# Low half of the second part of the up weights on all 128 partitions, and a full-tile fifth matmul in the up projection

### What does this kernel compute?

```python
tokens = layernorm(hidden).reshape(-1, 192)
probs = softmax(tokens @ router_w)
topw, topi = top_k(probs, 2)                     # 8 experts, 2 per token
gates = scatter(topw / topw.sum(-1), topi)
h = silu(einsum('td,edf->etf', tokens, w1))      # w1: 8 x 192 x 768, the up projection
y = einsum('etf,efd->etd', h, w2)                # the down projection
out = residual + einsum('te,etd->td', gates, y)
```

### Which lines change?

The tile of the low halves of B's weights gets 128 partitions instead of 64. GpSimd's subtraction fills all of them; the staged weights and `upB_hi` hold the 64 rows twice already, so the low halves stand twice as well. The fifth matmul then takes all of `xB` and all of `upB_lo`. It adds the product low*low, which was left out before. The number of matmuls, their columns and the number of loads from memory stay as they were.

```diff
@@ split_up, GpSimd, attention stage
-                    nc.gpsimd.tensor_tensor(upB_lo[:, c], up[0:LO, u, 1], upB_hi[0:LO, c].bitcast(f32), SUB).then_inc(split, 1)
+                    nc.gpsimd.tensor_tensor(upB_lo[:, c], up[:, u, 1], upB_hi[:, c].bitcast(f32), SUB).then_inc(split, 1)
@@ up, TensorE, expert stage
                         parts = ((xA_hi[:, u], upA_hi), (xA_hi[:, u], upA_lo), (xA_lo[:, u], upA_hi),
-                                 (xB[:, u], upB_hi), (xB[0:LO, u], upB_lo))
+                                 (xB[:, u], upB_hi), (xB[:, u], upB_lo))
@@ the tiles
         upA_hi, upA_lo, upB_hi, upB_lo = (sb(name, [p, EXP * FF], f32r) for name, p in (
-            ("upA_hi", P), ("upA_lo", P), ("upB_hi", P), ("upB_lo", LO)))
+            ("upA_hi", P), ("upA_lo", P), ("upB_hi", P), ("upB_lo", P)))
```

### What does the profiler show before the change?

The page is one execution under the profiler, slowest core; times in us unless marked ns, Lnnn a source line. Parts: engine busy times, 40 slices in busy tenths (PEclk is TensorE's granted clock), DMA queues, the critical chain, the costliest instruction groups (busy, mean ns, idle before and its releaser), DMA issues. The chain is left out here.

```text
span 780.8 us, 12667 instructions
## 1 busy us (share of the span) xinstructions
PE 665.2 (85%) x3284; PEld 514.4 (66%) x3285; DVE 426.0 (55%) x1258; ACT 222.8 (29%) x502; POOL 222.4 (28%) x235
## 2 busy tenths in 40 slices
PE   5488799887789999997659455999999999999994
PEld 2376466564567777774449354788887878788883
DVE  3697566555166877777256672353444444443541
ACT  0112333125332444440045141223232322223230
POOL 7100000002777300000000062345454444445442
PEclk9799999978666999997555576999999999999998
DMA  8632600001322000000024600122222222222210
GB/s 195 149 102 72 177 0 0 1 0 46 99 84 81 21 2 1 0 0 0 1 74 154 249 0 16 25 36 35 36 35 35 36 30 39 31 40 33 36 25 0
DMA packets 28368, 38.95 MB, mean 50 GB/s; under 512 B 6416, under 2 KB 24802, under 8 KB 28090
## 3 DMA queue, kind: packets, MB, share of 16 engines
q1 hardware_dynamic: 17592, 27.59, 12.2%
q0 software_dynamic: 10752, 11.08, 9.1%
HBM read 28.07 MB, written 9.76 MB: 48 GB/s over the span
## 5 line engine op out<-in xcount | busy, mean ns | idle before, releaser
L1552 POOL DMA_INDIRECT out_h<-exp_ys,exp_into x52 | 82.6, 1589 | 140.6 <-DVE exp_ys L1633 140.6
L1695 PE MATMUL ps<-down_w,exp_hT 128*128 x624 | 110.2, 326 | 1.1 <-DVE exp_hT L1622 1.1
L1586 ACT ACTIVATE exp_hs<-ps 128x768 f32<-128x768 f32 x52 | 42.2, 812 | 209.0 <-PE ps L1676 209.0
L1695 PEld LDWEIGHTS ps<-down_w,exp_hT 128*128 128x128 f32 x624 | 100.2, 190 | 1.5 <-issue 1.5
L1609 DVE COPY exp_meta<-exp_xs 128x1 f32<-128x1 f32 x52 | 8.0, 154 | 158.5 <-ACT exp_xg L1579 158.5
L1543 POOL DMA_INDIRECT exp_xs<-table,exp_row x52 | 51.5, 990 | 28.8 <-issue 14.9
L1622 DVE COPY exp_hT<-ps 128x768 f32<-128x768 f32 x52 | 49.3, 948 | 0.3 <-PE ps L1686 0.2
L1676 PE MATMUL ps<-all_upA_hi,exp_xA_hi 128*128 x104 | 46.7, 449 | 2.6 <-DVE exp_xB L1616 2.6
L1676 PE MATMUL ps<-all_upB_lo,exp_xB 64*128 x104 | 45.8, 441 | 0.0
L1043 PE MATMUL ps<-att_wall_hi,ttt_xt_hi 128*128 128x192 f32 (+1 forms) x144 | 39.8, 360 | 6.2 <-issue 6.2
L1686 PE MATMUL ps<-all_ident,exp_hs 128*128 128x128 f32 x312 | 43.3, 276 | 0.3 <-ACT exp_hs L1586 0.3
(11 more groups left out here) (359 smaller groups left out, 1438.3 us busy)
## 6 DMA issues: line engine op xcount, KB each, us to landing
down_w<-in_fw SPq DMA_DIRECT2D x1, 4608.0 KB, 14.3
image_winb<-in_win SPq DMA_DIRECT2D x8, 480.0 KB, 4.2
image_w5s<-in_w SPq DMA_DIRECT2D x5, 720.0 KB, 13.5
ttt_up<-in_fw SPq DMA_DIRECT2D x16, 192.0 KB, 2.4
ttt_up<-in_fw SPq DMA_DIRECT2D x32, 96.0 KB, 2.5
table<-route_xs SPq DMA_DIRECT2D x8, 289.5 KB, 3.1
out_h<-all_h SPq DMA_DIRECT2D x16, 96.0 KB
text_later<-early_tok SPq DMA_DIRECT2D x1, 1323.0 KB
```

The lines of the kernel that those rows point to most:

```text
L1552: pool.indirect_dma_start(out=acc, out_offset=bass.IndirectOffsetOnAxis(ap=into[:, u:u + 1], axis=0), in_=ys[:, u], in_offset=None, comput ...
L1586: nc.scalar.activation(hs[:, u].rearrange("p (b f) -> p b f", b=2), psb[:, 1024 * u:1024 * u + 1024].rearrange("p (b f) -> p b f", b=2)[:, ...
L1695: last = nc.tensor.matmul(psb[:, YC:YC + DM], hT[:, u, c], down_w[:, ds(e, 1), c].rearrange("p a d -> p (a d)"), start=(c == 0), stop=(c = ...
```

### How fast was the old version?

| | |
|---|---|
| time of the kernel before, median of 3 runs | 796.25 us (788.51 to 798.73) |
| span of the profiled execution, first to last instruction | 780.8 us |
| mean granted TensorE clock over the span | 0.883 |
| granted TensorE clock from 600 to 640 us, in the expert stage | 1.00 |
| PE (TensorE matmul) busy | 665.2 us (85%) |
| PEld (TensorE weight load) busy | 514.4 us (66%) |
| DVE (VectorE) busy | 426.0 us (55%) |
| ACT (ScalarE) busy | 222.8 us (29%) |
| POOL (GpSimd) busy | 222.4 us (28%) |
| share of the span in the chain that ended last, L1676 (up projection) | 17% |
| the same, L1695 (down projection) | 13% |

### What happened to the run time?

New time over old: 0.967, so faster.

The changed kernel takes 765.34 us (median of 5 runs, 756.8 to 777.21), the kernel before 791.34 us (5 runs, 788.51 to 798.73). The ratio is 0.967 with a 95% interval of 0.962 to 0.973, so the change saves some 26 us. Some executions are slow ones, at a lower granted clock; the ratios are formed without them, and as the profiled execution of the changed kernel is one of them (span 775.1 us, mean clock 0.853, where the profile before has 780.8 us and 0.883), the two profiles are compared in the expert stage from 530 to 740 us, where both have a clock of 1.00.

The account below looks back on a forecast made before the run. TensorE's matmuls were taken to bound the expert stage. Gap savings of 0.17 twice, 0.185, 0.115 and 0.11 us were summed as 0.58 us per slot, 30 us over 52 slots, for 766 us, range 758 to 776.

Parts of the forecast that it names:

- the changes of TensorE's row tile: Up projection, expert stage: changing between 64-row and full tiles costs the overlap of weight loads, both into and out of it.
- TensorE alone set the pace: Expert stage: in a later slot of 5.49 us the chain of waits holds nothing but TensorE's matmuls.
- the last gap: Last up matmul into the float32 transpose: falls from 0.37 to about 0.26 us, saving 0.11 us per slot.
- the chain through Silu, the copies of x and VectorE's split: Between up projections: ends 0.13 us before the next one starts, so does not depend on the shortened part.
- 52 slots of 0.58 us: Expert stage: the shortened gaps of the up projection save 0.58 us per slot, 30 us over 52 slots.
- Filling 128 partitions: GpSimd's subtraction: 128 instead of 64 partitions take the same time, 996 and 990 ns.
- the way to no gain: Granted clock falls to 0.9 over some 260 us, giving back 29 us, ending about 795 us; within 2%: chance 0.08.
- GpSimd's store: Expert stage: waits for VectorE's result, not an earlier store; its 3.6 us landing still fits a 4.9 us slot.

### Why was the prediction right, and where its sum was off?

The time came out as forecast, 765.34 us where 766 us was said, and so did the direction and the place of the cost, the changes of TensorE's row tile. But the prediction had TensorE alone set the pace, which failed, one term of its sum was too small, and part of the agreement is luck.

**The cause of the gain.** The kernel spent the time on changes of TensorE's row tile, not on the fifth matmul's work. The prediction read this from TensorE's timeline: full-tile matmuls start 0.17 to 0.18 us apart, but it takes 0.26 us from one into the 64-row matmul, 0.36 us out of it and 0.29 us behind that, and the weight loads at both changes come late, while those between equal tiles run ahead of their matmul:

```profile
598.15 0.18 PEld L1676 LDWEIGHTS ps<-all_upB_lo,exp_xB 64*128 64x128 f32 x1 [0.24 <-issue]
598.52 0.19 PEld L1676 LDWEIGHTS ps<-all_upA_hi,exp_xA_hi 128*128 128x128 f32 x1 [0.18 <-issue]
598.63 0.19 PEld L1676 LDWEIGHTS ps<-all_upA_lo,exp_xA_hi 128*128 128x128 f32 x1
```

This was right. With all ten matmuls on full tiles, the starts behind the second are 0.17 to 0.18 us apart, and the up projection takes 1.85 us in place of 2.52. With the two 64-row matmuls put side by side in the kernel before, the up projection took 2.24 us, the slot 5.31, and the kernel 776.26 us against 790.99. Each excursion from full tiles to the 64-row tile and back costs 0.085 + 0.185 + 0.115 = 0.385 us over the steady pace with one 64-row matmul in it, and 0.38 us with two of them side by side, so the 64-row matmul's own work is not what costs. More than two in a row were not tried. Fewer rows by themselves do not open the gap either: in the attention stage of the kernel before, at a clock of 1.00, pairs of 65-row and pairs of 128-row float32 matmuls take turns, and each pair starts 0.33 us behind the last, 0.165 us per matmul:

```profile
290.22 0.49 PE L1117 MATMUL ps<-att_pT_lo,ttt_rt_lo 65*128 65x192 f32 x2
290.55 0.49 PE L1116 MATMUL ps<-att_pT_hi,ttt_rt_hi 128*128 128x192 f32 x2
290.88 0.49 PE L1117 MATMUL ps<-att_pT_lo,ttt_rt_lo 65*128 65x192 f32 x2
```

The Trainium skill, "TensorEngine Tiling (Array Packing)", Key Properties, says that changing the tiling mode drains the TensorE. The trace agrees for the change between 64 and 128 rows: the weight loads at both changes stand idle (0.24 us into, 0.18 us out of) while those between equal tiles run ahead.

**A term too small: the last gap.** The prediction let the step from the last up matmul to the float32 transpose fall from 0.37 to 0.26 us, since the change of type stays; no row had shown that 0.26 us. It fell to 0.17 us (591.43 to 591.60): going from float32r to float32 costs nothing when the row tile stays. The step behind it fell too, from 0.16 us (599.79 to 599.95) to 0.11 us (591.60 to 591.71), and the sum had no term for that. To the start of the transposes TensorE saves 0.67 us per slot, to the start of the down projection 0.72 us (2.79, from 597.27 to 600.06, to 2.07, from 589.75 to 591.82), not 0.58.

**A step that failed: TensorE did not set the pace alone, and the other chain had no slack and did not keep its length.** The prediction said that TensorE's matmuls set the pace, and that the chain through Silu, the copies of x and VectorE's split ends 0.13 us before the next up projection and does not depend on the part that is shortened. Those 0.13 us are the handover from the end of VectorE's last write to the start of the matmul, not slack. In the changed kernel, where TensorE waits for exactly this, the step is the same, about 0.14 us in the steady slots of both kernels (the 0.13 and 0.15 us below come from rounded lines). So the chain through VectorE already ran without a gap in the kernel before. The profile showed no wait there, because the modelled end of the last transpose (602.01 + 0.82 = 602.83) lies behind the start of the up projection (602.76). The lines of the kernel before:

```profile
597.27 0.44 PE L1676 MATMUL ps<-all_upA_hi,exp_xA_hi 128*128 x1
...
599.42 0.43 PE L1676 MATMUL ps<-all_upB_lo,exp_xB 64*128 x1
...
599.79 0.33 PE L1663 MATMUL ps<-all_ident,exp_xs 128*128 128x128 f32 x1
...
599.89 0.81 ACT L1586 ACTIVATE exp_hs<-ps 128x768 f32<-128x768 f32 x1 [3.99 <-PE ps L1676]
599.95 0.27 PE L1664 MATMUL ps<-all_ident,exp_xs 128*64 128x128 f32 x1
...
600.06 2.12 PE L1695 MATMUL ps<-down_w,exp_hT 128*128 x12
...
602.01 0.82 PE L1686 MATMUL ps<-all_ident,exp_hs 128*128 128x128 f32 x6
...
602.34 0.29 DVE L1616 TENSOR_TENSOR exp_xB<-exp_xg,exp_xB 64x128 fp32r<-64x128 f32 x1
...
602.76 0.44 PE L1676 MATMUL ps<-all_upA_hi,exp_xA_hi 128*128 x1
```

| us, one slot | before | changed |
|---|---|---|
| start of up projection to start of its last matmul | 2.15 | 1.68 |
| that matmul, to the start of Silu | 0.47 | 0.37 |
| Silu to the end of the split of x | 2.74 | 2.90 |
| handover to the next up projection | 0.13 | 0.15 |
| slot | 5.49 | 5.10 |

The slot followed this chain, and the chain begins with the up projection itself, so it does depend on the shortened part. Its first two lines give 0.57 us, and the third gives 0.16 us back. That third line grew by GpSimd's gather instruction. In the shorter slot it overlaps VectorE's two casts of x, and they last until it is over: 452 and 382 ns, against 217 and 211. With the gather issued one place earlier in the changed kernel the casts took 0.22 and 0.21 us again and the slot was 4.92 us, which is the 5.49 us of the kernel before less 0.57. The kernel took 760.92 us, a difference that the times alone do not tell from noise. The same move in the kernel before left the slot at 5.50 us and gained nothing (ratio 1.006, 1.000 to 1.012). With the two 64-row matmuls side by side the slot fell by 0.18 us as well, what the first two lines lost there (0.09 and 0.10), and not by the 0.28 us that the up projection lost. The Trainium skill, "SBUF — State Buffer", Who interferes with whom, says that VectorE in a 2-port mode, which casts can enter, and GpSimd share a pair of ports as a lock, and that the one which comes second blocks in full. The trace agrees in its times, though it does not show the ports: the casts end 0.04 and 0.10 us behind the gather in the slot shown.

**The total.** The prediction took 52 slots of 0.58 us, 30 us. The chain through VectorE would have given 0.57 us per slot, nearly the same by another path, had the casts not been held; the steady slots give 52 of 0.40 us, 21 us. The trace, from the first to the last `upA_lo` matmul, gives 283.8 less 260.5, 23.3 us; the timed runs give 26.0 us, with an interval of 0.962 to 0.973, which is 22 to 30 us of 791.34. The 766 us was counted from a first median of 796.25 us for the kernel before, where the later one is 791.34: a saving too large, taken from a start too high, and that the two errors cancel is luck. Of the 2.3 us between 21 and 23.3 the larger part lies in the first two slots (13.4 us before, 11.3 us changed), where TensorE's clock rises in the middle of the second up projection before, and ahead of it in the changed kernel (granted clock 0.50 from 486 to 488 us and 0.97 from 488 to 493; changed, 0.50 from 497 to 501 us and 1.00 from 504 to 509).

**What else was right.** Filling 128 partitions costs GpSimd 996 ns in place of 990, and with this part of the change alone the kernel took 794.91 us against 790.99 (ratio 1.002, 0.997 to 1.006). The granted clock stayed at 1.00 from 530 us to 740 us with the denser matmuls, so the way to no gain that the prediction named, a clock of 0.9, did not come. GpSimd's store still waits for VectorE's result in 50 of 52 slots.

### What carries over to other kernels?

Read the cost of pipelined matmuls from the distance of their starts, and look for pairs where it jumps: a lone matmul with fewer rows can cost more than a full one, by what it does to its neighbours. Fill the tile up (here with rows that were there already and a product that does no harm), or put the small ones side by side, which here gave 0.18 of the 0.40 us per slot. Before promising the whole saving, follow every other chain of the loop to its end and take the handover for what it is: a constant 0.14 us between end and start is no slack. And ask what the shorter loop slides on top of: a GpSimd instruction that ran beside nothing may now run beside VectorE's casts.

### What did the runs show that was not expected?

- VectorE's casts from float32 to float32r in SBUF (128 elements on 128 partitions) take 0.22 us alone and up to 0.47 us when GpSimd's gather instruction is running. VectorE's two one-element copies ahead of them (593.33 and 593.45, 0.15 us each) ran beside the same gather and did not change. It is the instruction and not its transfer that holds them: in the kernel before the casts ran 1.2 us behind the gather's start, while its rows land only 2.7 us after their issue (median), and kept 0.22 us.
- TensorE goes from a 128-row float32r matmul to a 128-row float32 transpose at the steady 0.17 us. Behind the transposes the first float32r matmul is still followed by the second only 0.28 us later, as before. The type is not needed for that: with the two 64-row matmuls side by side, all in float32r, the same 0.28 us stood behind each of the two changes of tile.
- A transpose of 64 columns behind one of 128 does not open such a gap: 591.60 (128 columns), 591.71 (64), and the next matmul at 591.82.
